# A two-step inverse root for q and k, ahead of the softmax inverses, with k's halves sooner

## The edit

`first_step` is a third-order step on GpSimd (y(5/9 + (h y² - 5/6)²), a factor 1.5 too small), whose last operation is on VectorE in `last_steps`; three more VectorE operations there are a second-order step, which leaves both roots negated and a factor 1.5 too small. `SCALE` takes the factor back. On VectorE `last_steps` and `qk_norm` move ahead of `inverses`, the halves of q ahead of `t_lo`, which also goes behind one FFN event. On ScalarE `k_high` moves ahead of the FFN events 1 and 2, on GpSimd `k_low` ahead of `h_rest(1)`. The names of constants and semaphores are left out of the diff.

```diff
@@ -28,8 +28,8 @@
 KROW = 4 * HD
 LN_EPS, RMS_EPS = 1e-5, 1e-6
 RSQRT_BITS = float(0x5F3759DF - (1 << 22))
-NEWTON = 3
-SCALE = float(HD) ** -0.5
+STEP = 1.5
+SCALE = STEP * STEP * float(HD) ** -0.5
 
 
 
@@ -566,14 +566,11 @@
                 if not is_first(s):
                     run(t_hi, s)
                 run(exps, s.back(2), 0)
+                run(k_high, s.back(1))
                 ffn_event(s.back(2), 1)
                 ffn_event(s.back(2), 2)
                 store_out(s.back(2))
-                if filling(s.back(1)):
-                    run(k_high, s.back(1))
                 run(exps, s.back(2), 1)
-                if not filling(s.back(1)):
-                    run(k_high, s.back(1))
                 ffn_event(s.back(2), 4)
                 ffn_event(s.back(2), 3)
                 split_more(s)
@@ -637,8 +634,24 @@
                 v.tensor_scalar(rqk[:, :].bitcast(I32), half_ms[:, :].bitcast(I32), -0.5, RSQRT_BITS,
                                 ALU.mult, ALU.add).then_inc(S["seeded"], 1)
 
+            def last_steps(s):
+
+
+
+                dve.wait_ge(S["squared"], s.done())
+                v.scalar_tensor_tensor(out=rqk[:, :], in0=nt[:, :], scalar=5.0 / 9.0, in1=rqk[:, :],
+                                       op0=ALU.add, op1=ALU.mult).then_inc(S["stepped"], 1)
+                dve.wait_ge(S["stepped"], s.done())
+                v.scalar_tensor_tensor(out=nt[:, :], in0=half_ms[:, :], scalar=STEP * STEP, in1=rqk[:, :],
+                                       op0=ALU.mult, op1=ALU.mult).then_inc(S["z1"], 1)
+                dve.wait_ge(S["z1"], s.done())
+                v.tensor_tensor(nt[:, :], nt[:, :], rqk[:, :], ALU.mult).then_inc(S["z2"], 1)
+                dve.wait_ge(S["z2"], s.done())
+                v.scalar_tensor_tensor(out=rqk[:, :], in0=nt[:, :], scalar=-1.5, in1=rqk[:, :],
+                                       op0=ALU.add, op1=ALU.mult).then_inc(S["rooted"], 1)
+
             def qk_norm(s):
-                dve.wait_ge(S["newton"], s.done(0, NEWTON))
+                dve.wait_ge(S["rooted"], s.done())
                 wait(dve, S["lo_k"], s.done(1))
                 v.tensor_tensor(qk32[:, :].rearrange("p (h d) -> p h d", d=HD),
                                 qk_bank(s)[:, :].rearrange("p (h d) -> p h d", d=HD),
@@ -741,18 +754,19 @@
                     run(first_norm, s)
                 run(y_lo, s.back(4))
                 ffn_event(s.back(2), 0)
+                run(last_steps, s.back(1))
+                run(qk_norm, s.back(1))
                 run(inverses, s.back(3))
                 run(normalize, s.back(3))
                 run(residual, s.back(3))
+                run(q_high, s.back(1))
+                run(q_low, s.back(1))
+                ffn_event(s.back(2), 1)
                 if not is_first(s):
                     run(t_lo, s)
-                ffn_event(s.back(2), 1)
                 run(second_stats, s.back(3))
                 run(second_mean, s.back(3))
                 ffn_event(s.back(2), 2)
-                run(qk_norm, s.back(1))
-                run(q_high, s.back(1))
-                run(q_low, s.back(1))
                 ffn_event(s.back(2), 3)
                 run(second_norm, s.back(3))
                 ffn_event(s.back(2), 4)
@@ -790,20 +804,17 @@
                 pool.wait_ge(S["ve" + n + "_done"], s.done())
                 g.tensor_tensor(r[:, :], ve[:, :], neg_half[:, 0:1], ALU.pow).then_inc(S["rstd" + n + "_done"], 1)
 
-            def newton(s, n):
-
-                if n == 0:
-                    pool.wait_ge(S["seeded"], s.done())
-                else:
-                    pool.wait_ge(S["newton"], s.part(n, NEWTON))
+            def first_step(s):
+
+                pool.wait_ge(S["seeded"], s.done())
                 g.tensor_tensor(nt[:, :], half_ms[:, :], rqk[:, :], ALU.mult).then_inc(S["nt1"], 1)
-                pool.wait_ge(S["nt1"], s.part(n + 1, NEWTON))
+                pool.wait_ge(S["nt1"], s.done())
                 g.tensor_tensor(nt[:, :], nt[:, :], rqk[:, :], ALU.mult).then_inc(S["nt2"], 1)
-                pool.wait_ge(S["nt2"], s.part(n + 1, NEWTON))
-                g.tensor_tensor(nt[:, :], one_and_half[:, 0:1].broadcast_to([P, 2 * HEADS]), nt[:, :],
+                pool.wait_ge(S["nt2"], s.done())
+                g.tensor_tensor(nt[:, :], nt[:, :], five_sixths[:, 0:1].broadcast_to([P, 2 * HEADS]),
                                 ALU.subtract).then_inc(S["nt3"], 1)
-                pool.wait_ge(S["nt3"], s.part(n + 1, NEWTON))
-                g.tensor_tensor(rqk[:, :], rqk[:, :], nt[:, :], ALU.mult).then_inc(S["newton"], 1)
+                pool.wait_ge(S["nt3"], s.done())
+                g.tensor_tensor(nt[:, :], nt[:, :], nt[:, :], ALU.mult).then_inc(S["squared"], 1)
 
             def k_low(s):
 
@@ -823,13 +834,11 @@
             def emit(s):
                 run(variance, s, mv1, ve1, "1")
                 run(rstd, s, ve1, rstd1, "1")
-                run(newton, s.back(1), 0)
-                run(newton, s.back(1), 1)
-                run(newton, s.back(1), 2)
+                run(first_step, s.back(1))
+                run(k_low, s.back(1))
                 h_rest(s.back(2), 1)
                 run(variance, s.back(3), mv2, ve2, "2")
                 run(rstd, s.back(3), ve2, rstd2, "2")
-                run(k_low, s.back(1))
                 h_rest(s.back(2), 3)
                 h_rest(s.back(2), 5)
 
```

More of the change, by code:

```diff
@@ L155, in flamingo_block @@
         neg_half = sb("neg_half", [P, 1])
-        one_and_half = sb("one_and_half", [P, 1])
+        five_sixths = sb("five_sixths", [P, 1])
         eps = sb("eps", [P, 1])
@@ L220, in flamingo_block @@
             bn1 mv1_done ve1_done rstd1_done xn_done tr_done tT_hi_done tT_lo_done qk_done v_done
-            sq_done ss_done half_ms_done seeded newton nt1 nt2 nt3 norm_done hi_q hi_k lo_q lo_k qT_done kT_done
+            sq_done ss_done half_ms_done seeded nt1 nt2 nt3 squared stepped z1 z2 rooted norm_done hi_q hi_k lo_q lo_k qT_done kT_done
             v_taken s_done p_done pv_done oT_done o_done rinv_done attn_done x1_done bn2 mv2_done ve2_done rstd2_done yn_done
@@ L592, in _ @@
             v = nc.vector
-            v.memset(one_and_half[:, :], 1.5)
+            v.memset(five_sixths[:, :], 5.0 / 6.0)
             v.memset(neg_half[:, :], -0.5).then_inc(S["const_made"], 1)
```

## The program it belongs to

```python
def _rmsnorm(t):
    return t * jax.lax.rsqrt(jnp.mean(t * t, axis=-1, keepdims=True) + EPS)
...
q = _layernorm(x) @ Wq.T                      # heads of 8
kv = concat([ctx @ Wk.T, ctx @ Wv.T])         # k and v taken from alternate places
q, k = _rmsnorm(q), _rmsnorm(k)
attn = softmax(einsum('bhnd,bhmd->bhnm', q, k) * HEAD_DIM ** -0.5)
x = x + tanh(g_xattn) * einsum('bhnm,bhmd->bhnd', attn, v)
y = _layernorm(x)
x = x + tanh(g_ffn) * ((silu(y @ w_gate.T) * (y @ w_up.T)) @ w_down.T)
```

## Where the time went without the edit

| | |
|---|---|
| time, median of 3 runs (lowest to highest) | 521.12 us (518.76 to 523.34) |
| time of the profiled execution | 524.45 us |
| its span | 522.1 us |
| busy: TensorE / VectorE / ScalarE / GpSimd | 472.0 / 338.7 / 271.7 / 304.6 us |
| TensorE busy, 0 to 50 us / 50 to 100 us | 27.24 / 35.82 us |
| TensorE busy, 100 to 450 us | 342.86 us |
| TensorE busy, 450 to 522 us | 66.04 us |
| mean granted clock of the profiled execution | 0.95 |

### One profiled run, no edit

The page is one execution under the profiler, slowest core; times in us unless marked ns, Lnnn a source line. Parts: engine busy times, 40 slices in busy tenths (PEclk is TensorE's granted clock), DMA queues, the critical chain, the costliest instruction groups (busy, mean ns, idle before and its releaser), DMA issues.

```text
span 522.1 us, 14538 instructions
## 1 busy us (share of the span) xinstructions
PE 472.0 (90%) x5504; PEld 402.9 (77%) x5504; DVE 338.7 (65%) x783; ACT 271.7 (52%) x586; POOL 304.6 (58%) x649
## 2 busy tenths in 40 slices
PE   3376567999999999999999999999999999979997
PEld 3365556877987898788978888878988798759887
DVE  5657755777577766677577857777587757634341
ACT  3456455566456645665466635665366546522340
POOL 1555755677466764778467745776567746612240
PEclk9657877999999999999999999999999999979999
DMA  7267544356453344544364444355464545220101
GB/s 221 42 158 167 100 84 83 68 76 83 83 101 74 71 85 103 83 82 81 64 121 82 73 80 99 59 82 83 82 114 71 82 82 93 41 33 1 40 0 41
DMA packets 117131, 42.58 MB, mean 82 GB/s; under 512 B 102992, under 2 KB 116304, under 8 KB 117072
## 3 DMA queue, kind: packets, MB, share of 16 engines
q1 hardware_dynamic: 112800, 37.50, 40.2%
q10 hardware_dynamic: 4272, 4.20, 2.4%
HBM read 12.32 MB, written 4.19 MB: 32 GB/s over the span
## 4 chain that ended last, share of the span: by engine, by line
PE 63%; DMA 9%; DVE 9%; SPq 6%; issue 5%; ACT 4%; POOL 3%; POOLq 0%; DVEq 0%; ACTq 0%
PE bank L315 18%; PE bank L317 16%; PE bank L316 16%; DMA kT<-kz 9%; PE bank L383 5%; PE bank L368 4%; SPq L282 4%; SPq L274 3%; DVE qk L643 2%; ACT hb L533 1%; PE bank L401 1%; DVE q L658 1%; PE bank L393 1%; DVE wup_lo L598 1%; PE bank L325 1%
## 5 line engine op out<-in xcount | busy, mean ns | idle before, releaser
L821 POOL TENSOR_TENSOR h_lo<-hb,h_hi 128x512 fp32r<-128x512 f32 x64 | 82.4, 1287 | 67.8 <-ACT h_hi L537 67.8
L315 PE MATMUL bank<-yT_hi,wup_hi 128*128 128x512 f32 x256 | 106.4, 416 | 0.0
L317 PE MATMUL bank<-yT_hi,wup_lo 128*128 128x512 f32 x256 | 102.4, 400 | 0.0
L316 PE MATMUL bank<-yT_lo,wup_hi 128*128 128x512 f32 x256 | 102.3, 400 | 0.0
L483 ACT ACTIVATE p<-bank 128x512 f32<-128x512 f32 x128 | 69.3, 596 | 30.8 <-PE bank L368 29.8
L315 PE MATMUL bank<-wdn_hi,h_hi 128*128 128x256 f32 x256 | 74.2, 290 | 0.1
L714 DVE SCALAR_TENSOR_TENSOR hb<-hb,bank 128x512 f32<-128x512 f32 x64 | 44.0, 687 | 46.4 <-ACT hb L533 46.1
L317 PE MATMUL bank<-wdn_hi,h_lo 128*128 128x256 f32 x256 | 71.9, 281 | 0.0
L316 PE MATMUL bank<-wdn_lo,h_hi 128*128 128x256 f32 x256 | 71.8, 280 | 0.0
L812 POOL TENSOR_TENSOR kz<-qk,kz 128x256 f16<-128x256 f32 x64 | 47.4, 760 | 41.6 <-ACT kz L516 41.6
L315 PE MATMUL bank<-wqkv_hi,tT_hi 128*128 128x256 f32 x192 | 62.0, 323 | 5.7 <-DVE tT_lo L621 4.3
(11 more groups left out here) (69 smaller groups left out, 982.7 us busy)
## 6 DMA issues: line engine op xcount, KB each, us to landing
xbuf<-x SPq DMA_DIRECT2D x32, 128.0 KB, 2.1
cbuf<-ctx_in SPq DMA_DIRECT2D x32, 128.0 KB, 2.2
out<-obuf ACTq DMA_DIRECT2D x7, 512.0 KB, 2.9
stage<-w_up SPq DMA_DIRECT2D x4, 512.0 KB, 4.7
kT<-kz SPq DMA_TRANSPOSE x64, 4.4
stage<-w_down SPq DMA_DIRECT2D x2, 512.0 KB, 4.9
stage<-w_qkv SPq DMA_DIRECT2D x2, 384.0 KB, 3.9
qT<-q SPq DMA_TRANSPOSE x32, 3.3
```

The lines of the kernel that those rows point to most:

```text
L315: mm(o, lh, rh, start=first, stop=False)
L316: mm(o, lh, rl, start=False, stop=False)
L317: return mm(o, ll, rh, start=False, stop=last)
L821: g.tensor_tensor(h_lo[:, c, :], hb[:, c % 3, :], h_hi[:, c, :].bitcast(F32), ALU.subtract).then_inc(S["h_lo_done"], 1)
```

## Measured

Slower: a run takes 1.2% more time than it did.

The change made the kernel slower: 527.37 us, median of 4 runs (525.98 to 528.95), against 521.12 us; ratio 1.0123, 95% interval 1.0083 to 1.0163.

The account below looks back on a forecast made before the run. TensorE was taken to bound the loop (busy 342.86 of 350 us), while the first 100 us hung on the seed-to-qk chain. 521 - 7 (first slots) - 6 (kT) + 2 (later U, t_lo, G) gave about 510 us, range 503 to 520.

Parts of the forecast that it names:

- The forecast of the first slots (7 us): First 100 us: qk some 2.2 us sooner, kept whole in two early slots, about 1 us in three more; gain about 7 us.
- inverses, normalize and residual behind qk: From the third slot on, this work (about 1.3 us), which used to fill the wait, leaves a slot about 1 us gain.
- The forecast for kT (6 us of 7.9): In the loop, qk about 3.5 us sooner lets transposes issue early, removing perhaps 6 of TensorE's 7.9 us kT waits.
- the charge of 2 us for the later U, tT_lo and G: VectorE does 0.9 us more per slot; U, t_lo and next G come about 2 us later; 2 us charged in all.
- strongest way to slower: Late U and G free FFN banks late: 0.6 us in 24 slots, 14 us; 527 us; slower by over 1%: 0.12.

## Looking back

### Why the prediction was wrong

**The main cause.** The change made the kernel slower (527.4 us for 521.1) because VectorE, which now works on q and k first, frees TensorE's FFN banks too late. In 12 of the loop's 24 slots the last three FFN pieces took about 5.1 us instead of 4.3, and at each of two loop turns about 2 us more: 14.4 us in all. That is more than the 5.6 us won on kT in the loop and the 3.3 us won in the first slots: 14.4 - 5.6 - 3.3, and 0.7 elsewhere, make 6.2 us. The last 80 us won 4.8 more in the profiled pair, whose spans so differ by 1.5 us, while the medians differ by 6.25; the balance of the other executions is not known in detail. An experiment shows the cause in the times themselves: with VectorE's loop written out instead of turning, the changed kernel had a ratio of 1.0092 (1.0055 to 1.0129) to the kernel before, and with only q's two halves put back behind the U and G operations 0.9965 (0.9932 to 0.9998). The 13.8 us that the pieces lost in the written-out kernel went down to less than 0.1.

**The forecast of the first slots (7 us) was half right.** In each of the first six the root did take about 2.2 us less (seed to qk 2.9 us, before 5.0 to 5.1). Only 3.3 us were kept. The low half of the transposed input (tT_lo), which the next projection needs, moved behind q's halves; TensorE's waits for it in the first 97 us rose from 4.3 to 15.0 us, while those for xn fell from 15.3 to 6.9. TensorE's waits in this stretch, after the change:

```profile
PE bank L315 <- DVE tT_lo L618: 15.0, 7, 3.8
PE bank L325 <- DVE xn L612: 6.9, 2, 5.1
```

The prediction had allowed for inverses, normalize and residual behind qk, but not for q's halves ahead of tT_lo. Yet these are not the whole reason: with q's halves put back alone the waits for tT_lo were 5.6 us, and the first slots still took 94.3 us (93.8 in the changed kernel, 97.1 before). With the new arithmetic in the old order they took 92.2 us, so the order costs some 1.6 us there; what else kept the gain under 7 us stays open.

**The forecast for kT (6 us of 7.9) was right.** TensorE's waits for kT from 95 us on went from 7.9 to 0.7 us. One reading was off: 3.3 of the 7.9 us are a single wait at 460 us, behind the loop. The steps from transposes to scores became 5.6 us shorter in the loop, and 2.5 us shorter at that wait, behind which the granted clock no longer fell from 2.4 to 1.2 GHz.

**The step that failed was the charge of 2 us for the later U, tT_lo and G.** It measured 14.4 us. The prediction saw that U and the next G would come about 2 us later, and its strongest way to slower put 0.6 us of stall into 24 slots, 527 us in all; the mechanism that it named there is the one that came, with 0.77 us or more in 12 slots and 2 us in two. That its 527 us met the measured time is in part chance, since it had the turns at nothing and the first slots at 2 us instead of 3.3. The slack of the three banks was not read from the trace, where TensorE's start times give it: before, U ended 2.8 us and G 2.3 us ahead of the piece that needs its bank, in the slot looked at; after, both ended 0.05 us ahead. They came 2.9 us later, not 2. Without the 0.82 us by which q's halves became slower it would have been about 2.1 us (an estimate), which the slack of 2.3 us holds.

Two things made the lateness larger than its new operations do. First, q's halves ran beside GpSimd's work on k, which had begun behind most of theirs: 0.89 and 1.04 us instead of 0.43 and 0.69. With k's low halves put back alone they took 0.42 and 0.69 us, and the FFN pieces lost 3.2 us instead of 14.4, nearly all of it at the turns and in the slots behind them; kT's waits then came back, so nothing was won. The Trainium skill, page "SBUF — State Buffer", section "Who interferes with whom", says that VectorE and GpSimd share a pair of ports, and that a VectorE operation with two inputs in SBUF contends there with a GpSimd operation that reads SBUF. The subtraction of q, which has two such inputs, agrees with its 1.04 us beside GpSimd. The cast has one input, and that it contends for the same ports is not shown. Second, the loop turn. TensorE's first matmul past a turn came 4.7 and 4.4 us after the last G that its final piece waits for before the change, and 5.0 and 4.9 us after it since. Before, its remaining pieces filled all but 0.9 us or less of that time; now that G is late, 2.8 us stand empty. That the time is spent on TensorE's own code is inferred, not shown.

**What the prediction did not see: VectorE's code.** The loop is 24 instructions longer (283 before, 307 after). Given 24 idle instructions in its loop (and more ahead of it, so that it lies nearly where it does in the changed kernel), the kernel before took 533.6 us (ratio 1.0211), with stops of 4.75 and 1.58 us at a turn and 12.0 us more in the two slots behind the turns. The Trainium skill, page "Runtime: NRT & Kernel Launch", section "Instruction fetch mechanics", says that a taken branch out of the engine's current pages forces a fetch before execution goes on; the doubled packets of the instruction queue (11 to 22) and a memset that waits for nothing and starts 1.58 us late agree. In the changed kernel itself this is not the main cause: written out, it went from a ratio of 1.0123 (1.0083 to 1.0163) to 1.0092 (1.0055 to 1.0129), probably since TensorE stood at the turn at the same time. It is why q's halves put back alone, with the loop left, gave 531.1 us (ratio 1.0146) and no gain: with the loop written out as well the ratio was 0.9965.

**Left open:** why the medians differ by 6.25 us and the profiled executions by 1.5; what kept the gain of the first slots at 3.3 us; and from which length between 283 and 307 instructions on VectorE's loop stops at its turns.

### What to carry to other kernels

When work is moved forward on an engine with time to spare, read from the start times of the bounding engine how much slack each operation it is moved ahead of has, and allow for operations that become slower beside new neighbours; the busy share (VectorE 65% before) says nothing of it. When undoing one part brings no gain, look whether it uncovered a second stall: here bank waits and VectorE's stops at the turn lay side by side, and only taking both away brought the time back. Count the instructions of a looped program before adding a few: at the turn they can cost more than their own time.

### What the runs showed of the hardware that was not expected

- 24 more instructions in VectorE's loop of eight slots: two stops at a turn, 4.75 and 1.58 us, and 22 instruction packets instead of 11. Written out without a loop, the kernel before ran as fast as with it (ratio 0.9981, 0.9958 to 1.0004).
- A VectorE cast of 128x512 from fp32 to fp16 took 0.42 us alone and 0.89 us beside a GpSimd subtraction; VectorE's subtraction that follows it took 0.69 and 1.04 us, and GpSimd's own 0.68 and 0.85.
- In all ten kernels TensorE's first matmul behind a turn came 4.3 to 5.2 us after the end of the G that its final piece waits for; the idle time that showed of it was 0.4 to 2.8 us, the longer the later G came for that piece.
